# Slots of the self attention moved, norms of the first batch on DVE with a spread by PE, parameters and choice of primitives in front of Q and K

**Profiler page.** The page is one execution under the profiler, slowest core; times in us unless marked ns, Lnnn a source line. Parts: engine busy times, 40 slices in busy tenths (PEclk is TensorE's granted clock), DMA queues, the critical chain, the costliest instruction groups (busy, mean ns, idle before and its releaser), DMA issues.

```text
span 1714.8 us, 23505 instructions
## 1 busy us (share of the span) xinstructions
PE 1535.1 (90%) x6690; PEld 668.9 (39%) x6690; DVE 1016.9 (59%) x1993; ACT 881.2 (51%) x1157; POOL 493.8 (29%) x881
## 2 busy tenths in 40 slices
PE   4599898989899999958989899999998799999999
PEld 2223323232323333323333334333343266676766
DVE  3287777677877778766767677777766220122220
ACT  1177777677777777723546465655665400213121
POOL 5340605060515144234352443625421000000000
PEclk9599999999999999977999899999999999999999
DMA  4422404040404041042334323334230367000000
GB/s 157 107 73 41 106 5 107 5 105 4 106 3 107 5 117 37 26 112 72 97 92 121 91 78 105 108 81 129 55 112 22 113 170 193 17 24 12 24 12 25
DMA packets 100853, 127.61 MB, mean 74 GB/s; under 512 B 10358, under 2 KB 86838, under 8 KB 99478
## 3 DMA queue, kind: packets, MB, share of 16 engines
q1 hardware_dynamic: 96924, 118.68, 25.2%
q10 hardware_dynamic: 3840, 7.87, 1.8%
HBM read 91.46 MB, written 35.05 MB: 74 GB/s over the span
## 4 chain that ended last, share of the span: by engine, by line
PE 68%; DVE 13%; issue 7%; ACT 5%; DMA 2%; POOL 2%; SPq 1%; DVEq 0%; ACTq 0%; POOLq 0%
PE psum L611 10%; PE psum L744 7%; PE psum L928 7%; PE psum L919 6%; PE psum L718 5%; PE psum L730 4%; PE psum L708 4%; DVE SS L1428 4%; PE psum L866 3%; PE psum L582 3%; PE psum L873 3%; DVE mx L1559 3%; PE psum L695 3%; PE psum L594 3%; PE psum L601 3%
## 5 line engine op out<-in xcount | busy, mean ns | idle before, releaser
L1428 DVE SCALAR_TENSOR_TENSOR SS<-psum,cs,G 128x512 f32<-128x512 f32 x512 | 358.0, 744 | 150.7 <-ACT G L960 126.7
L1559 DVE TENSOR_REDUCE mx<-psum 128x1 f32<-128x512 f32 x480 | 312.8, 688 | 141.3 <-PE psum L718 137.8
L1050 ACT ACTIVATE PP<-psum 128x1024 f32<-128x1024 f32 x256 | 257.6, 1023 | 175.8 <-PE psum L730 168.2
L611 PE MATMUL psum<-PP,v 128*64 128x512 f32 x1024 | 282.8, 631 | 4.2 <-ACT PP L966 3.8
L966 ACT ACTIVATE PP<-SS 128x1024 f32<-128x1024 f32 x256 | 269.6, 1053 | 31.9 <-DVE SS L1428 30.9
L960 ACT ACTIVATE G<-psum,cs 128x512 f32<-128x512 f32 x256 | 176.0, 687 | 152.3 <-PE psum L601 140.7
L718 PE MATMUL psum<-heads 96*128 96x512 bf16 x480 | 172.7, 390 | 16.5 <-DVE mx L1559 12.7
L730 PE MATMUL psum<-heads 99*128 99x512 bf16 x508 | 155.6, 389 | 17.2 <-issue 17.0
L744 PE MATMUL psum<-PP,vx 128*32 128x512 f32 x1024 | 140.1, 620 | 4.7 <-ACT PP L1050 4.7
L1125 ACT ACTIVATE heads<-psum 128x512 f32<-128x512 f32 x64 | 38.2, 597 | 160.5 <-PE psum L919 160.5
L718 PEld LDWEIGHTS psum<-heads 96*128 96x128 bf16 x480 | 46.9, 98 | 185.7 <-DVE mx L1559 141.7
(11 more groups left out here) (199 smaller groups left out, 1949.1 us busy)
## 6 DMA issues: line engine op xcount, KB each, us to landing
scr_xk<-part SPq DMA_DIRECT2D x96, 128.0 KB
heads<-scr_xk SPq DMA_DIRECT2D x32, 384.0 KB, 4.2
sq<-scr_n SPq DMA_DIRECT2D x32, 256.0 KB
heads<-scr_q SPq DMA_DIRECT2D x64, 128.0 KB, 4.2
heads<-scr_k SPq DMA_DIRECT2D x64, 128.0 KB, 4.5
v<-in_mask SPq DMA_DIRECT2D x8, 1024.0 KB, 5.1
scr_k<-part SPq DMA_DIRECT2D x48, 128.0 KB
scr_xq<-part SPq DMA_DIRECT2D x48, 128.0 KB
```

The source lines that it names most:

```text
L611: last = nc.tensor.matmul(ACC[64 * half:64 * half + 64], v1[:, par, kb, h], PP[:, kb // 2, 2 * (kb % 2) + half], start=(kb == 0), stop=(kb ...
L1050: nc.scalar.activation(PP[:, kb % 2, 2 * p:2 * p + 2], psum[:, 2 * p:2 * p + 2], ACT.Exp, scale=float(XD) ** -0.5).then_inc(xexp_done, 1)
L1428: vec.scalar_tensor_tensor(SS[:, kb % 2, half], PAIR[kb % 2][half][:], cs[:, half, h:h + 1], G[:, kb % 2], ALU.mult, (ALU.add, ALU.subtrac ...
L1559: vec.tensor_reduce(mx[:, i % NB, 4 * g + i // NB:4 * g + i // NB + 1], MAXB[i % 2], AX.X, ALU.max, negate=True).then_inc(m_done, 1)
```

**Old kernel.**

- median of 3 runs (lowest to highest): 1716.61 us (1712.75 to 1717.61)
- profiled execution: its time, its span: 1716.59 us, 1714.8 us
- busy share of the span: PE, DVE, ACT, POOL: 90%, 59%, 51%, 29%
- 34 to 80 us: PE busy, granted clock: 19.95 of 46 us, 0.64
- 630 to 730 us: busy PE, DVE, ACT: 91.59, 78.86, 74.01 of 100 us
- 730 to 780 us: PE busy, granted clock: 29.55 of 50 us, 0.73
- 780 to 800 us: PE busy, granted clock: 15.92 of 20 us, 0.59

**Reference program.**

```python
x = x + self_attention(layernorm(x))      # 8 heads, two maps each (q1 k1, q2 k2), 16 wide
x = x + cross_attention(layernorm(x), ctx, mask)   # 16 heads of 16
x = x + ffn(layernorm(x))                 # weights composed of 32 of 64 primitives

# self attention
L1 = l2norm(q1) @ l2norm(k1).T * cos_scale
L2 = l2norm(q2) @ l2norm(k2).T * cos_scale
G = tanh(delta_gain * (L1 - L2))
A1, A2 = softmax(L1 + G), softmax(L2 - G)
y = (A1 - lambda_full * A2) @ v
y = y * rsqrt(mean(y * y) + 1e-5) * subln_weight * 0.5
out = y @ Wo.T + bo

# ffn weights
vals, idx = top_k(logits, 32)
W = einsum("k,kir,kro->io", softmax(vals), A[idx], B[idx])
```

**Modification.** The two lists of slots of the self attention move the head transposes and the jobs around them, and one job now gathers all four norms of a batch. For the first batch DVE takes the inverse root of the norms on all 128 rows, PE spreads it with a new constant matrix, and DVE multiplies and splits q and k; SyncE writes and places each half of the heads in turn. The parameters and the ranking of the primitives move on DVE and ACT in front of q and k. At the passage to the cross attention, keys are read ahead of the last queries, and the jobs between the first maxima move forward. The core of the diff (`rank_primitives`, `mark_chosen`, `take_chosen`, `choose`, `write_heads` and `place_heads` hold the lines that stood in place before; DVE's `rsqrt`, which was there for the layer norms, stands below):

```diff
 SELF_JOBS = (
-    (0, "ss", 0), (1, "ss", 1), (2, "head", 7), (4, "v", 0), (6, "head", 0), (8, "v", 1), (10, "head", 1),
-    (14, "head", 2), (15, "yT", 0), (16, "yT", 1), (18, "head", 3), (19, "o", 0), (20, "o", 1), (21, "xT", 0),
-    (22, "head", 4), (23, "xT", 1), (25, "q", 0), (26, "head", 5), (27, "q", 1), (28, "k", 0), (29, "k", 1),
-    (30, "head", 6))
+    (1, "ss", 0), (2, "v", 0), (3, "head", 7), (6, "v", 1), (7, "head", 0), (11, "head", 1), (13, "yT", 0), (14, "yT", 1),
+    (15, "head", 2), (17, "o", 0), (18, "o", 1), (19, "head", 3), (21, "xT", 0), (22, "xT", 1), (23, "head", 4),
+    (25, "q", 0), (26, "q", 1), (27, "head", 5), (28, "k", 0), (29, "k", 1), (30, "head", 6))
 SELF_AHEAD = (
-    (0, "xT", 0), (1, "xT", 1), (2, "q", 0), (3, "q", 1), (4, "k", 0), (5, "k", 1), (6, "ss", 0), (7, "ss", 1),
-    (8, "v", 0), (9, "v", 1))
+    (0, "xT", 0), (1, "xT", 1), (2, "q", 0), (3, "q", 1), (4, "k", 0), (5, "k", 1), (6, "ss", 0), (8, "v", 0),
+    (9, "v", 1))
 SELF_LAST = (
-    (2, "head", 7), (6, "head", 0), (10, "head", 1), (12, "yT", 0), (13, "yT", 1), (15, "head", 2), (18, "head", 3),
-    (20, "o", 0), (22, "o", 1), (24, "head", 4), (27, "head", 5), (30, "head", 6))
+    (3, "head", 7), (7, "head", 0), (11, "head", 1), (13, "yT", 0), (14, "yT", 1), (16, "head", 2), (19, "head", 3),
+    (21, "o", 0), (23, "o", 1), (25, "head", 4), (27, "head", 5), (30, "head", 6))
...
-AHEAD_SLOTS = {1: 0, 3: 1, 5: 2, 7: 3, 11: 4, 17: 5, 19: 6, 21: 7, 23: 8, 28: 9}
+AHEAD_SLOTS = {0: 0, 2: 1, 6: 2, 8: 3, 12: 4, 15: 5, 17: 6, 18: 7, 20: 8, 28: 9}
...
+            sp.dma_start(xs[:, 1], x[1]).then_inc(s_second, 16)
+            for b in range(2, B):
                 sp.dma_start(xs[:, b], x[b]).then_inc(s_x, 16)
-            sp.dma_start(wx[:], w_cross).then_inc(s_const, 16)
+            sp.dma_start(wx[:], w_cross).then_inc(s_wx, 16)
...
+            def spread_first_heads():
+
+                for c in range(KC):
+                    sp.wait_ge(parts_ready, 1 + 2 * c + 2)
+                    write_heads(c)
+                    sp.wait_ge(scr_written[c], 80)
+                    place_heads(0, c)
...
+            sp.wait_ge(xheads_ready, 2 * 48)
+            sp.wait_ge(l_ps, 2 * B * TILES)
+            read_keys(0)
+            sp.wait_ge(mask_read, 1)
+            load_mask(1)
+            sp.wait_ge(xheads_ready, 2 * 48 + 16)
+            read_keys(1)
+            sp.dma_start(kx[XK:XK + 3], scr_one).then_inc(ones_loaded, 16)
+            sp.wait_ge(xheads_ready, 2 * 48 + 32)
             sp.wait_ge(xscr_written[1], 144)
             read_queries(2)
-            sp.wait_ge(xheads_ready, 3 * 48)
-            sp.wait_ge(l_ps, 2 * B * TILES)
-            read_keys(0)
-            sp.dma_start(kx[XK:XK + 3], scr_one).then_inc(ones_loaded, 16)
-            sp.wait_ge(mask_read, 1)
-            load_mask(1)
-            sp.wait_ge(xheads_ready, 3 * 48 + 16)
-            read_keys(1)
-            sp.wait_ge(xheads_ready, 3 * 48 + 32)
             read_keys(2)
...
-                    pe.wait_ge(sq_ready, at(n, 4, 2 * i + 2))
+                    pe.wait_ge(sq_ready, at(n, 4, 4))
...
-                    for j in (2 * i, 2 * i + 1):
+                    for j in range(4):
                         last = nc.tensor.matmul(o[32 * j:32 * j + 32], gather16, sq[:, j], start=True, stop=True)
...
+            def choose(n):
...
+            choose(0)
+            pe.wait_ge(inverse_ready, 1)
+            for j in (0, 2, 1, 3):
+                nc.tensor.matmul(bank[2 + j], spread16[32 * j:32 * j + 32], inverse512[32 * j:32 * j + 32],
+                                 start=True, stop=True).then_inc(spread_ps, 1)
             for job in second.each(AFTER_NEXT):
+                if job[:2] == ("k", 0):
+                    choose(1)
                 self_job(job, second, 1, 1)
+            pe.wait_ge(picked, 2)
+            pe.wait_ge(parts_ready, 5)
...
                     if i == 3:
                         behind_job("head", 7)
                 ahead_job("mxT", -1, 0)
-                pe.wait_ge(xheads_ready, 3 * 48 + 32)
+                pe.wait_ge(xheads_ready, 2 * 48 + 32)
                 for i in range(16):
                     first_max_tile(1, i, masked)
-                    if i == 5:
+                    if i == 1:
                         behind_job("yT", 0)
                         behind_job("yT", 1)
-                    elif i == 8:
+                    elif i == 3:
                         behind_job("o", 0)
+                    elif i == 5:
+                        behind_job("o", 1)
+                    elif i == 7:
+                        ahead_job("xT", 0, 1)
+                        ahead_job("xT", 1, 1)
                     elif i == 11:
-                        behind_job("o", 1)
-                ahead_job("xT", 0, 1)
-                ahead_job("xT", 1, 1)
-                ahead_job("q", 0, 1)
-                ahead_job("count", 0, 0)
+                        ahead_job("q", 0, 1)
+                        ahead_job("count", 0, 0)
...
-            inverse_norms(0)
-            parts(0)
...
-                    r = slice(64 * i, 64 * i + 64)
-                    if i == 0 and (not isinstance(n, int) or n):
-                        dve.wait_ge(norm_written, at(n, 64, 0))
-                    vec.tensor_scalar(norm[r], JOB[k][r], COS_EPS ** 2, HAT ** -2, ALU.max, ALU.mult
+                    if not isinstance(n, int) or n > 1:
+                        dve.wait_ge(norm_written, at(n, 64, -64))
+                    vec.tensor_scalar(norm, JOB[k], COS_EPS ** 2, HAT ** -2, ALU.max, ALU.mult
...
-                    if others and t == 14:
+                    if others and t == 13:
                         cross_normalise(0)
-                    if others and t == 20:
+                    if others and t == 16:
                         cross_statistics(1)
...
             statistics(0)
-            normalise(0)
-            dve.wait_ge(s_x, 16 * (B - 1))
-            statistics(1)
-            for job in ahead.each({"q", "k", "ss"}):
-                evacuate_job(job, 0, 0)
-            normalise(1)
             dve.wait_ge(s_const, N_CONST)
             chd = scalars[:, C_CHD:C_CHD + H]
             link(vec.tensor_reduce(tot[:], chd, AX.X, ALU.add))
@@ -1629,6 +1672,9 @@
                 link(vec.tensor_tensor(scalars[:, k:k + DH], scalars[:, q:q + DH], scalars[:, k:k + DH], ALU.mult))
                 link(vec.tensor_reduce(scalars[:, q:q + 1], scalars[:, k:k + DH], AX.X, ALU.add))
             vec.tensor_copy(newm[:], scalars[:, C_LQ1:C_LQ1 + 1]).then_inc(s_ptan, 1)
+            rank_primitives(0)
+            normalise(0)
+            rank_primitives(1)
...
+            dve.wait_ge(s_second, 16)
+            statistics(1)
+            mark_chosen(0)
+            for job in ahead.each({"q", "k", "ss"}):
+                evacuate_job(job, 0, 0)
+            k, count_ = ahead.of["ss", 0][2:]
+            dve.wait_ge(job_read[k], 1 + count_)
+            rsqrt(inverse512, norm, scratch512)
+            vec.nop().then_inc(inverse_ready, 1)
+            normalise(1)
+            for n, j in enumerate((0, 2, 1, 3)):
+                dve.wait_ge(spread_ps, n + 1)
+                link(vec.tensor_tensor(raw[:, j], bank[2 + j], raw[:, j], ALU.mult))
+                link(vec.tensor_copy(part16[:, 0, j], raw[:, j]))
+                vec.tensor_tensor(part16[:, 1, j], raw[:, j], part16[:, 0, j], ALU.subtract).then_inc(parts_ready, 1)
+            take_chosen(0)
+            mark_chosen(1)
             for job in second.each({"q", "k"}):
                 evacuate_job(job, 1, 1)
+            take_chosen(1)
+            dve.wait_ge(s_par, 1)
+            dve.wait_ge(s_x, 16 * (B - 2))
...
-            for i in range(6):
-                first_max_tile(1, i)
             find_masked(1)
             for half in range(2):
                 sum_masked(1, half)
             count_masked(1)
-            for i in range(6, 10):
+            for i in range(4):
                 first_max_tile(1, i)
             evacuate_job(behind.of["o", 0], B - 1, 1)
-            for i in range(10, 13):
+            for i in range(4, 6):
                 first_max_tile(1, i)
             evacuate_job(behind.of["o", 1], B - 1, 1)
             cross_normalise(1)
-            for i in range(13, 16):
+            for i in range(6, 12):
                 first_max_tile(1, i)
             finish_cross("count", 0, 0, in_ahead("count", 0, 0))
+            for i in range(12, 16):
+                first_max_tile(1, i)
...
-    consts = np.zeros((P, P + 32), np.float32)
+    consts = np.zeros((P, 2 * P + 32), np.float32)
     consts[:, 0:P] = np.eye(P)
-    consts[:, P:] = i[:, None] // DH == i[None, 0:32]
+    consts[:, P:P + 32] = i[:, None] // DH == i[None, 0:32]
+    consts[:, P + 32:] = i[:, None] % 32 == i[None, :] // DH
```

(113 more changed lines are left out.)

10 lines of the change are left out of this document (5 added, 5 removed).

**Effect.** New time over old: 0.9736, so faster.

The kernel takes 1669.71 us (median; 1668.07 to 1671.29), against 1714.86 us before: a ratio of 0.9736, with a 95% interval of 0.9716 to 0.9755. That is 45 us less, inside the predicted range. The profiled execution spans 1667.8 us, 47.0 us less than the one before.

A forecast was written before the change was run, and what follows sets the result against it. The prediction took a serial chain to bound the start, PE the turns, and late keys and PE working alone after DVE's maxima to cost the passage; 18, 15 and 10 us sum to 43, giving 1674 us, range 1655 to 1697.

The forecast's parts named there:

- The start: Before the first score: norms inverted and spread by DVE and PE, not DRAM and POOL; writes start near 47, 18 us saved.
- The turns: Eight self attention turns: later head transposes remove PE's 33.4 us accumulator-copy waits, part reappearing behind DVE's scores; 15 us saved.
- The passage: Self to cross attention: first keys read earlier, transposes and projection moved under DVE's maxima; 10 of some 15 us saved.
- The rival: Turns: moved slots make each head wait at a new place, twice as long, costing 33 us; 1732 us; slower 0.04.

**Why the prediction was right in its sum and not in all of its reasons.**

**Outcome.** 1669.7 us were measured, 1674 forecast. The three terms came out at 17.1, 17.2 and 14.5 us (18, 15 and 10 forecast), and 1.8 us were lost in the rest. No one cause makes the 45 us: they come from three places of like size, the serial start, the turns of the self attention and the passage to the cross attention. With the first batch's norms put back on DRAM and POOL the kernel took 12.0 us more; with the output projections and their neighbours put back in the middle of the turn it took 16.1 more; with the cross attention's jobs in the last turn and the order of its key reads put back it took 11.7 more; one gather job in place of two, alone on the kernel before, took 12.7 us off. These overlap and don't add: the middle of the turn alone gives back nearly all that the turns gained.

**The start: right, 17.1 for 18, with a term and a reading off.** The serial chain from the norms to the heads was the bound, and DVE with PE is the shorter way: the writes of the heads start at 48.1 us (47 forecast), the first score at 62.5. The way from the copied norms to the first write was summed up to 12.8 us and took 16.1; the ten operations of the inverse root took 10.2 us in place of 7.0, of which the first two took 4.35 us. Norms that came 1.8 us earlier made up for part of it. One reading was wrong too. The prediction took 67.48 us for the first write of the heads before; it was that of the second half, the first began at 61.2. So the way to the first write got 13 us shorter, not 20, and the other 4 us come from placing the first half without queueing behind the second half's writes (18.3 us from first write to first score before, 14.3 after). In the first turn 2.3 us went back: it took 78.5 us in place of 76.1, at a mean granted clock of 0.92 in place of 0.97; from 105.4 to 112.2 us the clock was 0.50, the lower of its two levels (1.2 of 2.4 GHz), and PE had stood idle from 104.0 to 106.8, behind a normalisation of 3.58 us on DVE. With the middle of the turns as before the first turn took 76.3 us.

**The turns: the size near by luck, the cause wrong.** The failed step is that the head transposes, moved a slot later, would free PE of 33.4 us of waits for the copy of the accumulator, at the price of new waits for DVE's scores, and so save 15 us. The waits went, to 1.0 us; but with the heads alone moved, on the kernel before, PE waited 32.4 us for the tanh, a turn took 84.6 us in place of 84.8, and the kernel was 3.6 us slower, by a last turn that grew by 8.7. Raising the waits for the tanh in the kernel after from 16.9 to 30.0 us, by moving the value projections out of two slots, cost nothing. In the kernel after, the heads put one slot earlier again, with an output projection among the jobs that changed places with them, took 6.0 us more, so their place may count there; that was not separated. In this loop PE, DVE and ScalarE release each other slot by slot, so a wait of PE that is removed in one slot returns in another unless some engine gets its work done in less time or at a better moment. The runs point to two things that did that. First, the four gather matmuls of the norms, each on 32 columns of the array, run side by side when they stand in one job: PE's time for them fell from 15.8 to 8.3 us in the turns, which the prediction did not see. The Trainium skill's page "TensorE: Matmul & The Clock Gate" (section "Measured speedup vs the span model") gives a measured speedup of 2.38 for three matmuls of 32 columns packed side by side. The traces agree in kind, with four in 1.11 us where two took 1.08. Second, the output projections, 2 us of PE each that wait for nothing, now stand in slots 17 and 18, where DVE makes no scores for 3 us because of the normalisation of a later batch, which POOL's work draws out, and then catches up; with them and the jobs around them back in 19 and 20 PE waited 0.97 and 0.58 us while DVE caught up, then DVE idled 1.07 and 1.47 us while PE projected, and a turn was 84.7 us again in place of 81.1.

**The passage: more than forecast, 14.5 for 10, with a cause that the prediction left out.** The wait of 8.2 us for the first keys went entirely. The prediction laid it to the keys' reads standing behind the last queries', and priced the new order. With the old order alone put back the kernel took 1670.6 us, and PE waited 0.7 us, so the new order was not needed. The cross attention's transposes and query projections, which stand two or three slots earlier in the last turn, are enough to bring the keys nearly in time: the second half of their parts is in DRAM before the last scores are done. With these slots back as well PE waited 8.7 us. The new order with the old slots was not run. By the rows of the kernel before (a load of 4.6 us that could have begun at 738.3, the last values done at 741.9) it would have left an estimated 1 us of the wait, so the predicted cause is not refuted. The other 6.3 us are the transposes and the projection that now run before the maxima end, as forecast: DVE, whose maxima stay, idles 4.3 us of the passage in place of 19.7. This was read from the traces and not isolated by a run.

**The rival.** That moved heads would bring a wait at a new place, twice as long, was named as the way to a slower kernel, at 1732 us. With the heads alone moved PE did wait at a new place, about one for one and not twice; in the kernel after, the one gather job and the new middle of the turn outweigh it.

**What to carry to other kernels.**

In a loop where several engines release each other every slot, the total of one engine's waits in a table is not a price: move one cause and see whether the length of the turn changes. Put long jobs that wait for nothing into the slots in which another engine is known to be held up (here a normalisation on DVE), not where they leave that engine idle afterwards. Matmuls that fill only 32 columns belong next to each other, on different 32 partitions of the output, and a late transfer can be cured at its producer's slot, with the order of the queue as it was.

**What the runs showed of the hardware.**

Four matmuls of 32 output columns in float32 cost PE 1.11 us together, about as much as two (1.08).

Work of DVE was held up while POOL ran. In the kernel after, the last addition of a head (0.29 us elsewhere) took 1.80 us under POOL's product for the outputs; the timeline:

```profile
245.76 1.91 POOL L1240 TENSOR_TENSOR Y<-Y,rms 128x1024 f32<-128x1024 f32 x1
246.01 1.80 DVE L1488 TENSOR_TENSOR Y<-t 128x128 f32<-128x128 f32 x1
```

It ended 0.14 us after POOL's (245.76 + 1.91 = 247.67, 246.01 + 1.80 = 247.81). Of the 64 such additions of this kernel, all 20 that took over 0.35 us ended 0.14 or 0.15 us after a POOL instruction that had begun before them; the 33 that met no POOL instruction took 0.29. The normalisation of a batch took 1.39 us in the start, with POOL idle, and 3.16 us in a turn of the kernel whose output projections were put back, from 265.58 on, where POOL added the bias of another batch from 265.25 to 267.62. The Trainium skill's page "SBUF — State Buffer" (section "Who interferes with whom") says that a DVE instruction with two SBUF inputs contends with a POOL instruction that reads SBUF, and that issue order decides who blocks. The trace agrees for the addition of a head, which has two. The normalisation, which reads one tensor, was held up in the same way: of its four operations, 0.40 us each alone, the one beside POOL's bias took 2.19 us and ended 0.15 us after it.
